# Splitting a two-layer transformer's first load into four, and moving two pieces of VectorE work to ScalarE

### What is the reference?

```python
x = x + _L0_xattn_ref(_layernorm(x), ctx_512, Wk, bk, Wq, bq, ...)   # causal self-attention + cross-attention
x = x + _L0_ffn_ref(_layernorm(x), ...)      # 16 experts, top 4, and a shared one
x = x + _L1_xattn_ref(_layernorm(x), ctx_512, ...)
x = x + _L1_ffn_ref(_layernorm(x), ...)      # 8 experts, top 2

# inside _L0_xattn_ref: 16 heads of 16 columns, scale = 1/4
q, k, v = _heads(x @ Wq + bq), _heads(x @ Wk + bk), _heads(x @ Wv + bv)
y = softmax(causal(q @ k.T * scale)) @ v
qc, kc, vc = _heads(x @ Wcq + bcq), _heads(ctx @ Wck + bck), _heads(ctx @ Wcv + bcv)
y = y + softmax(qc @ kc.T * scale) @ vc
return y @ Wp + bp
```

### What does the change do?

The transfer of x becomes four, one for each batch, with a semaphore each; the statistics are taken tile by tile in unrolled code and wait for the batch they need. The query and key weights are loaded on ScalarE's queue, behind the constants, and ScalarE reorders their columns within the first stage; the destination now lives through all of the first layer's stages. TensorE's first projection waits for the small bias transfer of its own stage. In the preparation of the cross-attention the masked keys of half 0 are still written by VectorE, and those of half 1 by ScalarE, as key x mask + bias x mask, where VectorE makes the masked bias first.

```diff
 def norm_stats_dve(nc, dve, g, b):
-    with dve.Fori(0, NT // 4) as i:
-        for k in range(4):
-            nc.vector.bn_stats(b.st6[:, bass.ds(4 * i + k, 1), :].squeeze(1), g.X[:, bass.ds(4 * i + k, 1), :].squeeze(1))\
-                .then_inc(b.s_stats, 1)
+    for t in range(NT):
+        if t % TPB == 0:
+            dve.wait_ge(b.s_x[t // TPB], 16)
+        nc.vector.bn_stats(b.st6[:, t, :], g.X[:, t, :]).then_inc(b.s_stats, 1)
...
-                sp.dma_start(g.X[:, :, :], g.inputs["x"].rearrange("(t p) c -> p t c", p=P)).then_inc(s_x, 16)
-                loads = [(g.w0[:, i, :, :], g.inputs["attn0"][i].rearrange("(c p) n -> p c n", p=P)) for i in range(5)]
+                for k in range(B):
+                    sp.dma_start(g.X[:, k * TPB:(k + 1) * TPB, :], g.inputs["x"][k * T:(k + 1) * T, :].rearrange("(t p) c -> p t c", p=P))\
+                        .then_inc(b.s_x[k], 16)
+                loads = [(g.w0[:, i, :, :], g.inputs["attn0"][i].rearrange("(c p) n -> p c n", p=P)) for i in range(2, 5)]
...
             def _(act):
                 act.dma_start(g.consts[:, :], g.inputs["consts_d"]).then_inc(s_const, 16)
+                for a in range(2):
+                    act.dma_start(g.w0[:, a, :, :], g.inputs["attn0"][a].rearrange("(c p) n -> p c n", p=P)).then_inc(s_wqk, 16)
+                act.wait_ge(s_wqk, 32)
+                for a in range(2):
+                    for m in range(CC):
+                        nc.scalar.activation(g.wqk[:, a, m, :].rearrange("p (c d h) -> p c d h", c=CC, d=D0),
+                                             g.w0[:, a, m, :].rearrange("p (c h d) -> p c d h", c=CC, d=D0), ACT.Copy)
                 act.wait_ge(g.s_eps, 1)
                 norm_stats_act(nc, act, g, b)
...
-                project(0, QUERY, (s_wqk, CC))
-                pe.wait_ge(s_wqk, 2 * CC)
+                project(0, QUERY, (s_bias, 16))
...
-                for a in range(2):
-                    for m in range(CC):
-                        nc.vector.tensor_copy(wqk[:, a, m, :].rearrange("p (c d h) -> p c d h", c=CC, d=D0),
-                                              g.w0[:, a, m, :].rearrange("p (c h d) -> p c d h", c=CC, d=D0)).then_inc(s_wqk, 1)
...
+            @block.scalar
+            def _(act):
+                act.wait_ge(s_own, 1)
+                act.wait_ge(s_k, CC)
+                for h in range(HC):
+                    nc.scalar.activation(g.A0[:, :, 1, h * S:(h + 1) * S], kp[1][:, :B * S].rearrange("p (b s) -> p b s", b=B),
+                                         ACT.Identity, bias=own[:, h:h + 1], scale=const(g, "headmask")[:, h:h + 1])
+
             @block.vector
             def _(dve):
-                for c in range(CC):
-                    dve.wait_ge(s_k, c + 1)
-                    for h in range(HC):
-                        nc.vector.tensor_scalar(
-                            g.A0[:, :, c, h * S:(h + 1) * S], kp[c][:, :B * S].rearrange("p (b s) -> p b s", b=B),
-                            g.bias_cols[:, 3 * CC + c:3 * CC + c + 1], const(g, "headmask")[:, h:h + 1],
-                            ALU.add, ALU.mult)
+                nc.vector.tensor_scalar(own[:, :], const(g, "headmask"), g.bias_cols[:, 4 * CC - 1:4 * CC], None, ALU.mult)\
+                    .then_inc(s_own, 1)
+                dve.wait_ge(s_k, 1)
+                for h in range(HC):
+                    nc.vector.tensor_scalar(
+                        g.A0[:, :, 0, h * S:(h + 1) * S], kp[0][:, :B * S].rearrange("p (b s) -> p b s", b=B),
+                        g.bias_cols[:, 3 * CC:3 * CC + 1], const(g, "headmask")[:, h:h + 1], ALU.add, ALU.mult)
                 dve.wait_ge(s_zero, 1)
```

More of the change, by code:

```diff
@@ L155, in tiles @@
                     step(4 * i + k, k)
-        s_x = st.enter_context(nc.semaphore("ld_x"))
+        b.s_x = [st.enter_context(nc.semaphore(f"ld_x{k}")) for k in range(B)]
+        s_wqk = st.enter_context(nc.semaphore("ld_wqk"))
         s_const = st.enter_context(nc.semaphore("ld_const"))
@@ L192, in _ @@
             def _(dve):
-                dve.wait_ge(s_x, 16)
                 norm_stats_dve(nc, dve, g, b)
@@ L253, in sem @@
             return st.enter_context(nc.semaphore("sa_" + name))
-        wqk = sb("wqk", [P, 2, CC, C])
         full = sb("full", [P, 2, T])
@@ L273, in stage_self_attention @@
         pa = ps("pa", [P, T])
-        s_wqk, s_init, s_minus, s_bias, s_bq = sem("wqk"), sem("init"), sem("minus_ones"), sem("bias"), sem("bq")
+        s_init, s_minus, s_bias, s_bq = sem("init"), sem("minus_ones"), sem("bias"), sem("bq")
         s_proj, s_full = [sem("q"), sem("k")], [sem("q_out"), sem("k_out")]
@@ L414, in project @@
                     for m in chunks:
-                        last = nc.tensor.matmul(pa[:, :], wqk[:, a, m, c * P:(c + 1) * P], g.XT[:, m, b * T:(b + 1) * T],
+                        last = nc.tensor.matmul(pa[:, :], g.wqk[:, a, m, c * P:(c + 1) * P], g.XT[:, m, b * T:(b + 1) * T],
                                                 start=m == 0, stop=m == CC - 1)
@@ L688, in stage_cross_prepare0 @@
         s_ctx2, s_zero = st.enter_context(nc.semaphore("c0_ctx2_made")), st.enter_context(nc.semaphore("c0_zeroed"))
-        s_k, s_v, s_done = (st.enter_context(nc.semaphore("c0_" + n)) for n in ("k", "v", "done"))
+        s_k, s_v, s_done, s_own = (st.enter_context(nc.semaphore("c0_" + n)) for n in ("k", "v", "done", "own_bias"))
+        own = st.enter_context(nc.sbuf_tensor("c0_own_bias", [P, HC], FP32))
         with nc.Block() as block:
@@ L1993, in build @@
             g.w0 = sb0("w0", [P, 5, CC, C])
+            g.wqk = sb0("wqk", [P, 2, CC, C])
             g.wc0 = sb0("wc0", [P, 2, C])
```

### What did one profiled run look like?

How to read it: one execution, slowest core, us unless ns; L and a number is a source line. 1 busy time by engine, 2 the same in 40 slices (tenths; PEclk the granted TensorE clock), 3 DMA queues, 4 the chain that set the end, 5 groups by cost and what they waited for, 6 DMA issues and landing times. The chain is left out here.

```text
span 1157.0 us, 15636 instructions
## 1 busy us (share of the span) xinstructions
PE 951.9 (82%) x4821; PEld 606.5 (52%) x4821; DVE 553.7 (48%) x1400; ACT 430.8 (37%) x990; POOL 515.7 (45%) x681
## 2 busy tenths in 40 slices
PE   2466888887669996989999993899995399999996
PEld 1223344343346774767777771566664156666664
DVE  5344455555347774932222223899983422222221
ACT  2114455554415543855555551222230222222221
POOL 0414354442325553003984434566630346666663
PEclk9859899998879997969999997999997599999999
DMA  5326233331100002214444444433312622222221
GB/s 164 99 79 209 62 86 85 82 85 34 42 1 19 20 20 92 78 32 133 139 139 137 139 131 153 134 118 95 98 51 100 239 37 44 45 42 44 46 44 13
DMA packets 60783, 98.62 MB, mean 85 GB/s; under 512 B 12960, under 2 KB 49632, under 8 KB 60064
## 3 DMA queue, kind: packets, MB, share of 16 engines
q1 hardware_dynamic: 44960, 69.00, 19.1%
q0 software_dynamic: 15600, 28.23, 10.8%
q10 hardware_dynamic: 144, 0.39, 0.1%
HBM read 68.09 MB, written 30.21 MB: 85 GB/s over the span
## 5 line engine op out<-in xcount | busy, mean ns | idle before, releaser
L1914 DVE COPY el_hT<-el_h 128x128 f32<-128x128 f32 (+1 forms) x134 | 54.7, 408 | 300.4 <-PE el_h L1862 300.4
L1740 POOL DMA_INDIRECT el_xg<-rows_l,FROM x118 | 113.9, 965 | 147.0 <-PE el_x L1844 123.6
L1831 PE MATMUL el_gu<-gate_up_sb_l,el_xT 128*128 x312 | 142.0, 598 | 1.8 <-ACT el_xT L1886 1.8
L579 ACT ACTIVATE sa_pT<-sa_ps_unit 128x512 f32<-128x512 f32 (+1 forms) x176 | 92.2, 559 | 106.8 <-PE sa_ps_unit L462 106.3
L1880 ACT ACTIVATE el_sil<-el_gu 128x128 f32<-128x128 f32 (+1 forms) x134 | 49.6, 370 | 219.4 <-PE el_gu L1831 219.4
L1831 PE MATMUL el_gu<-shared_weights,el_xT 128*128 x380 | 109.7, 412 | 3.3 <-ACT el_xT L1886 1.5
L330 POOL TENSOR_SCALAR_AFFINE_SELECT sa_pT<-sa_pT 128x256 f32<-128x256 f32 (+1 forms) x96 | 45.5, 482 | 131.7 <-ACT sa_pT L579 131.7
L637 DVE CUSTOM_DVE_ANT_0 sa_masked<-sa_ps_s,sa_mask 128x384 bf16<-128x384 f32 (+1 forms) x128 | 75.1, 620 | 40.5 <-PE sa_ps_s L447 40.4
L462 PE MATMUL sa_ps_unit<-sa_stack 99*128 99x512 bf16 (+3 forms) x256 | 65.3, 312 | 34.8 <-DMA sa_stack<-sa_mrow 34.4
L1831 PEld LDWEIGHTS el_gu<-gate_up_sb_l,el_xT 128*128 128x128 f32 x312 | 56.8, 192 | 59.5 <-issue 59.5
L1831 PEld LDWEIGHTS el_gu<-shared_weights,el_xT 128*128 128x128 f32 x380 | 66.0, 193 | 40.8 <-issue 35.5
(11 more groups left out here) (237 smaller groups left out, 1854.9 us busy)
## 6 DMA issues: line engine op xcount, KB each, us to landing
sorted_y_l<-el_yg SPq DMA_DIRECT2D x95, 128.0 KB
split_keys<-sa_parts SPq DMA_DIRECT2D x16, 384.0 KB, 2.5
sa_stack<-split_keys SPq DMA_DIRECT2D x32, 192.0 KB
shared_weights<-gate_up_l SPq DMA_DIRECT2D x1, 4352.0 KB, 13.3
sa_stack<-split_keys SPq DMA_DIRECT2D x32, 128.0 KB
rows_l<-x_xn SPq DMA_DIRECT2D x32, 128.0 KB, 1.7
shared_weights<-down_l SPq DMA_DIRECT2D x8, 512.0 KB, 4.1
down_sb_l<-down_l SPq DMA_DIRECT2D x1, 2176.0 KB, 8.2
```

What stands on the lines that cost most here:

```text
L579: nc.scalar.activation(pT[j][:, lo:hi, :], unit[n % 3][:, :(hi - lo) * w].rearrange("p (h t) -> p h t", h=hi - lo), ACT.Exp).then_inc(s_ex, 1)
L1740: nc.gpsimd.indirect_dma_start(xg[:, t % R, :], None, g.rows[m.name], bass.IndirectOffsetOnAxis(ap=g.FROM[:, t - first:t - first + 1], axi ...
L1831: last = nc.tensor.matmul(gu_ps[r % 2][:, n:n + w], xT[:, r % 2, c, :], gate_up[:, e_mid, c, n:n + w], start=c == 0, stop=c == CC - 1)
L1914: nc.vector.tensor_copy(hT[:, r % 2, :, :].rearrange("p c n -> p (c n)"), h_ps[:, :I]).then_inc(s_he, 1)
```

### How long did it take before?

| | |
|---|---|
| median of three runs | 1152.71 us (1150.26 to 1158.35) |
| the profiled execution's own time | 1158.83 us |
| its span | 1157.0 us |
| TensorE matmul busy | 951.9 us (82%) |
| VectorE busy | 553.7 us (48%) |
| ScalarE busy | 430.8 us (37%) |
| GpSimd busy | 515.7 us (45%) |
| mean granted TensorE clock | 0.915 of full |

### Did it help?

Run time went down by 0.7%.

| | before | after |
|---|---|---|
| median of 18 runs each | 1155.55 us (1150.26 to 1161.72) | 1148.26 us (1141.65 to 1151.44) |
| ratio after / before | | 0.993, 95% interval 0.9914 to 0.9946 |
| the profiled execution: its own time, span | 1158.83, 1157.0 us | 1146.23, 1144.4 us |
| mean granted TensorE clock in it | 0.915 | 0.923 |
| TensorE, VectorE, ScalarE busy | 951.9, 553.7, 430.8 us | 946.1, 546.8, 437.8 us |

The ratio is worth 8.1 us of 1155.55 (0.007 x 1155.55), with 6.2 to 9.9 us as its interval; the two medians lie 7.3 us apart. The three runs shown ahead of the prediction had a median of 1152.71 us; 18 runs put the kernel before at 1155.55 us, and the gain is read from the ratio.

What follows compares the result with a forecast made beforehand. Changed places were taken as serial stretches whose savings move all that follows: 2.5 + 0.5 + 3.6 = 6.6 us off 1152.7 us, giving 1146 us, between 1140 and 1152.5 us in 8 of 10 cases.

Steps and rivals of the forecast that it cites:

- The statistics overlap the loading, 2.5 us: Start: twelve of 16 statistics overlap x's loading, 1.33 us follow, weights delay landing 1.5 us; gain 5.33 - 1.33 - 1.5 = 2.5 us.
- From there to the projection: First projection: TensorE waits for the bias (28.62 us) instead of VectorE's reordering (29.15 us); gain 0.5 us.
- ScalarE's reordering is done before the square root, whose table load stays in the path: Start: four 128x256 operations at 380 ns end long before the square root is wanted; its table load expected to stay.
- The preparation, 3.6 us: Cross-attention preparation: half the masked keys (3.7 us) leave VectorE, which still ends last, near 318 us; gain 3.6 us.
- A clock lower by 0.01 as the way to a slower kernel: Whole kernel: shifted stages drawing a 0.01 lower TensorE clock cost about 10 us, ending near 1156 us; no separate chance given.

### Why was the prediction right: two serial stretches, 6.7 us?

The kernel got faster by 0.7% (0.993, 0.9914 to 0.9946), that is 8.1 us with 6.2 to 9.9 as the interval. The prediction was 1146 us, a gain of 6.6 us; 1148.26 us was measured. The forecast set out from a starting point 2.8 us too low, the three runs' 1152.71 us; 6.6 us below the 1155.55 us of 18 runs is 1149 us.

**The main cause** is that two stretches in which all later work waits became shorter by 6.7 us in the traces. The preparation of the cross-attention takes 7.7 us and not 11.3 us, because VectorE, which ends it, writes 8 blocks of masked keys (3.71 us) and not 16 (7.33 us), and the first projection of the self-attention starts at 26.04 us and not at 29.15 us. Each was timed alone: with only the new preparation the kernel took 1150.92 us against 1156.53 us (5.4 us, interval 3.6 to 7.3), and with only the new start 1152.36 us against 1156.53 us (3.5 us, interval 1.5 to 5.6). The two sum to 8.9 us, in agreement with the 8.1 us of both together.

**Point by point.**

- *The statistics overlap the loading, 2.5 us.* Only the last four of 16 were to follow the last landing, which two weight matrices loaded beside x were to delay by 1.5 us. The statistics ended 3.1 us earlier. The first that had to wait for all of x began at 10.74 us before, and the last four began at 11.55 us after (12.96 - 1.41), 0.8 us later and not 1.5. The size of the delay was nearly right: with the weights behind x again the statistics ended at 11.64 us and not at 12.96 us, 1.3 us earlier. What the sum missed is 0.5 us in two parts: x in four pieces with nothing beside it has landed by 10.2 us (11.64 - 1.40), where x in one piece landed at 10.4 us, and VectorE began 0.34 us after that one landing but within 0.05 us of the landing of a piece. Whether the hardware loop around the old statistics made those 0.34 us was not tested. The last four statistics took 1.41 us, against 1.33 predicted.
- *From there to the projection.* The prediction had 0.5 us here, from waiting for the bias in place of VectorE's reordering of the weights; it gave 0.36 us. The same 0.36 us was lost on the way to the next stage, where the blocks' first instructions are 2.75 us apart (23.79 against 26.54 us), and the prediction had no term for that. The sum is 3.1 us, 3.0 predicted, and that this is so close is luck: one step gave 0.6 us more than forecast and the others 0.5 us less.
- *ScalarE's reordering is done before the square root, whose table load stays in the path.* Both came so: the load took 1.28 us at 13.95 us. The four copies took 614 ns and more each and not 380, and ended at 10.50 us, which cost nothing. ScalarE's Copy had taken a load of its own at 2.25 us, in idle time, and the root took another. This agrees with the Trainium skill, "ScalarE: Activation LUTs", section "Table sets: the hidden batching unit", by which square root has its own set and the cheap functions are in every set: the 16 copies after the root took no load.
- *The preparation, 3.6 us.* Half of the masked keys leave VectorE, which stays the last to end; 3.61 us measured. ScalarE's operations took 572 ns each and not 400 to 550, which cost nothing: it ended 1.5 us ahead of VectorE. The Trainium skill, "ScalarE: Activation LUTs", section "What ACT_TABLE_LOAD costs", has 186 ns + 0.833 ns a column and about 93 ns for each operand by pointer, which by an estimate is 585 ns for these 256 columns and two pointers. The trace's 572 ns agree.
- *A clock lower by 0.01 as the way to a slower kernel.* It did not come. Over the runs the mean of the granted clock was 0.9204 after (18 runs) and 0.9189 before (19 runs of the kernel before). The clock goes with the scatter, though: a straight line through the 19 runs of the kernel before is 6.9 us lower for 0.01 more clock, one through the 18 after 7.5 us, where the prediction had about 10 us. The traced pair differs by 12.6 us, of which 6.7 are the two stretches; the rest appears in code that the change does not touch.

**What stays open.** The measured 8.1 us is 1.4 above the two stretches, which the interval allows. The mean clock was higher by 0.0015, and at about 7 us for 0.01 that is 1 us of the 1.4, an estimate from the runs; whether the change raised the clock or chance did is not shown. A part may be that TensorE stands idle for 2.64 us and not 5.86 us at the end of the preparation: the cross-attention stage took 132.2 and 133.3 us behind the long preparation in two traces, and 127.9 to 130.9 us behind the short one in five. Filling that idle time with matmuls behind the old preparation gave 128.4 us for the stage in the trace, but the whole kernel gained 0.1% with an interval from 0.9973 to 1.0007. It is plausible, and not shown by time. Nor is it settled that loading and reordering the weights on ScalarE costs anything: with that part left out the first projection started 1.1 to 1.3 us earlier still, and the ratio was 0.9939 (0.9921 to 0.9958) against 0.993.

### What carries over to other kernels?

Look for the places where every engine waits for one: work taken there from the engine that ends last shortened the stretch by its full time here (3.62 us less on VectorE, 3.61 us less for the stretch), however small its share of the span. Load in as many pieces as the first consumer works in, and count what a second queue takes from the transfer that is waited for: in the traces here 512 KB of weights delayed the end of the statistics by 1.3 us to save 0.4 us later. When a change is worth less than the scatter of the clock, compare stretches of the traces and many runs, not two spans.

### What did the hardware show beyond the expected?

- The same code draws a fall of TensorE's clock of different length from one execution to the next. In two executions of the new start the key projection took 3.78 us at half clock and 1.98 us at full clock, and the second query projection began at 39.46 and 37.68 us; in three executions of the old start it began at 40.44, 43.87 and 43.09 us. This one place moved the start of that projection by up to 3.4 us.
- Four matmuls of no use, put where TensorE would wait 3.1 us for the bias, kept the clock at full through both projections in the one trace: they took 1.88 and 1.98 us and not 3.78 us each. The ratio to the kernel before was 0.9884 (0.9851 to 0.9917), against 0.993 (0.9914 to 0.9946) without them. The Trainium skill, "TensorE: Matmul & The Clock Gate", section "What's actually happening", says that the clock follows how busy TensorE has been recently, and that it has two levels; the traces agree with both, since every granted clock in them is 1.2 or 2.4 GHz and it fell behind 3.1 us of idle time and not behind 0.9. What the four matmuls are worth to the whole kernel is open. The first projection began 1.4 us later and the second query projection 2.3 us earlier, but in the trace that lead was gone at the start of the cross-attention's preparation (307.32 against 307.24 us). The gain in time rests on four runs, whose interval touches that of the changed kernel; their mean clock was 0.928 against 0.9204, and where the program drew it was not examined.
- ScalarE took 614 to 635 ns for a reordering copy of 128x256 within SBUF, whose reads step over 16 elements, against 378 to 405 ns for its evictions of the same size from PSUM in the same trace. Which of the two differences makes it slower was not tested.
